# First attention: the l2 norm taken from the normalisation's variance, and the rectified square in one VectorE operation

### What is the reference?

```python
def _layernorm(x, axis=-1, eps=1e-05):
    m = jnp.mean(x, axis=axis, keepdims=True)
    v = jnp.var(x, axis=axis, keepdims=True)
    return (x - m) / jnp.sqrt(v + eps)

def _L0_attn_ref(x, w, uv_w, o_w, gamma, beta, g, res_scale):
    E, S = (256, 128)
    eps = 1e-05
    sqrt_s = math.sqrt(S)
    norm = jnp.maximum(jnp.linalg.norm(x, axis=-1, keepdims=True), eps)
    xn = x / norm * g
    uv = jax.nn.silu(xn @ uv_w)
    u, v, base = (uv[..., :E], uv[..., E:2 * E], uv[..., 2 * E:])
    qk_base = base[:, :, None, :] * gamma + beta
    q, k = (qk_base[:, :, 0, :], qk_base[:, :, 1, :])
    qk = jnp.einsum('bms,bns->bmn', q, k)
    ...
    qk = qk + w[idx][None, :, :]
    kernel = jnp.square(jax.nn.relu(qk / sqrt_s))
    out = u * jnp.einsum('bmn,bne->bme', kernel, v)
    out = out @ o_w
    return x * res_scale + out

h = h + _L0_attn_ref(_layernorm(h, axis=-1), ...)   # first attention
h = h + _L0_ffn_ref(_layernorm(h, axis=-1), ...)    # product keys, top 16 of 64 twice, per head
h = h + _L1_attn_ref(_layernorm(h, axis=-1), ...)
h = h + _L1_ffn_ref(_layernorm(h, axis=-1), ...)    # experts, top 1
```

### Which lines change?

The normalisation of the first attention no longer hands its scaled result to a second round of squares and sums. A second root is taken of the same PSUM variance, times 128 and without the epsilon, as `spreadn`: the root of 128 times the variance. VectorE multiplies it by the normalisation's reciprocal (`unitn`), bounds it below (`unitc`), inverts it (`unitr`), and TensorE gathers that into the even PSUM banks, out of which the centred values have been copied. The `ones` matrix and its load go away. In the attention, `max(b, 0) * b` on VectorE replaces the rectification on ScalarE and the square on GpSimd; the factor 1/128 that the rectification held as the root of 1/128 goes into the gate.

```diff
@@ -104,7 +104,7 @@
     "tokw": ("tokw",),
     "pat": ("pat",),
     "tok": ("ident", "centre64", "wq", "w3", "pos"),
-    "gau": ("centre", "mean", "ones", "back", "uvw", "relpos", "ow"),
+    "gau": ("centre", "mean", "back", "uvw", "relpos", "ow"),
     "keys": ("mean64", "blk32", "down", "identb", "up"),
     "block": ("qkv", "rope", "headmask", "wo", "w1", "w2"),
     "moe": ("wr", "br", "order", "sortb", "sortf", "mw2"),
@@ -178,7 +178,6 @@
         gres = view(arena3, 8 * Q, 2, Q)
         vtok = view(arena3, 10 * Q, 2, 4, 2 * P)[0:SEQ]
         biased = view(arena3, 10 * Q + 16 * P, 2, 4, SEQ)[0:SEQ]
-        relu = view(arena3, 12 * Q + 16 * P, 2, 4, SEQ)[0:SEQ]
         sd, pt = (view(arena3, EXPERTS * 4 * P + 2 * HEADS * SEQ * k, 2, HEADS, SEQ)[0:SEQ] for k in range(2))
         kern = view(arena3, 14 * Q + 16 * P, 2, 4, SEQ)[0:SEQ]
 
@@ -209,6 +208,7 @@
         hjob = view(arena6, 2 * P, 2, 4, P)
         vaug = view(arena5, 0, IMAGES, HEADS, HD + 1)[0:SEQ]
         qg, kg, base = (view(arena6, 2 * Q * k, 2, Q) for k in range(3))
+        spreadn, unitn, unitc, unitr = (view(arena6, Q * k, Q) for k in range(4))
         restq, restsq = (view(arena6, 4 * P * k, 4, HEADS, REST) for k in range(2))
         pe_ = view(arena6, 0, 2, HEADS, SEQ)[0:SEQ]
 
@@ -477,12 +477,6 @@
                 pool.wait_ge(sem("tok_rec"), c + 1)
                 pool.tensor_tensor(gact[:, c, :], gnum[:, c, :], grec[:, c, :], ALU.mult).then_inc(sem("tok_tanh"), 1)
 
-            for c in range(4):
-                pool.wait_ge(sem("gau_relu"), c + 1)
-                pool.tensor_tensor(kern[:, c % 2], relu[:, c % 2], relu[:, c % 2], ALU.mult) \
-                    .then_inc(sem("gau_kernel"), 1)
-
-
             def rest_queries():
 
                 pool.wait_ge(sem("q_ln"), 16)
@@ -643,13 +637,13 @@
                 act.activation(gexp[:, c, :], B[:, c, 0:CHUNK], ACT.Exp, bias=bn[:, 0:1]).then_inc(sem("tok_exp"), 1)
 
 
-            ln_scalar(act, LN_GAU)
-            for c in range(4):
-                act.wait_ge(sem("ln_done"), 4 * LN_GAU + c + 1)
-                act.activation(quarter(sq, c), quarter(xn, c), ACT.Square).then_inc(sem("l2_squared"), 1)
-            for c in range(4):
-                act.wait_ge(sem("l2_sum"), c + 1)
-                act.activation(dev[:, c * SEQ:(c + 1) * SEQ], B[:, 2 * c + 1, 0:SEQ], ACT.Sqrt) \
+
+            warm(act, ACT.Sqrt, LN_GAU)
+            for c in range(4):
+                ln_square(act, LN_GAU, c)
+            for c in range(4):
+                ln_deviation(act, LN_GAU, c)
+                act.activation(spreadn[:, c * SEQ:(c + 1) * SEQ], B[:, 2 * c + 1, 0:SEQ], ACT.Sqrt, scale=float(P)) \
                    .then_inc(sem("l2_norm"), 1)
             warm(act, ACT.Silu, 6)
 
@@ -667,16 +661,9 @@
                                    B[0:SEQ, k + (3 if pr == 0 else 0), :].rearrange("p (i n) -> p i n", i=2),
                                    ACT.Silu).then_inc(sem("gau_vtok"), 1)
 
-            def gau_relu(c):
-                act.wait_ge(sem("gau_biased"), c + 1)
-                act.activation(relu[:, c % 2], biased[:, c % 2], ACT.Relu, scale=float(1.0 / np.sqrt(np.float32(P)))) \
-                   .then_inc(sem("gau_relu"), 1)
-
             for c in range(0, 4, 2):
                 gau_silu(c)
                 gau_silu(c + 1)
-                gau_relu(c)
-                gau_relu(c + 1)
 
 
             ln_scalar(act, LN_KEYS)
@@ -986,13 +973,18 @@
 
 
             loaded(pe, "centre")
-            ln_tensor(pe, LN_GAU, h, "tok_h", lambda c: c + 2)
-            for c in range(4):
-                pe.wait_ge(sem("l2_squared"), c + 1)
-                spread(pe, "ones", sq, c * Q, SEQ, 2 * c + 1).then_inc(sem("l2_sum"), 1)
-            for c in range(4):
-                pe.wait_ge(sem("l2_steps"), 2 * c + 2)
-                gathered(pe, inv[:, c * SEQ:(c + 1) * SEQ], SEQ, 2 * c + 1).then_inc(sem("l2_inverse"), 1)
+            for c in range(4):
+                pe.wait_ge(sem("tok_h"), c + 2)
+                ln_centre(pe, c, h)
+            for c in range(4):
+                ln_variance(pe, LN_GAU, c)
+            for c in range(4):
+                pe.wait_ge(sem("l2_norm"), c + 1)
+                ln_back(pe, LN_GAU, c)
+            for c in range(4):
+                pe.wait_ge(sem("ln_out"), c + 1)
+                pe.wait_ge(sem("l2_inverted"), c + 1)
+                gathered(pe, unitr[:, c * SEQ:(c + 1) * SEQ], SEQ, 2 * c).then_inc(sem("l2_inverse"), 1)
 
             def gau_in(c):
                 k = 4 * (c % 2)
@@ -1528,16 +1520,27 @@
             tok_tokens(3)
 
 
-            ln_vector(dve, LN_GAU, xn)
-            for c in range(4):
-                at = slice(c * SEQ, (c + 1) * SEQ)
+            strip = [slice(c * SEQ, (c + 1) * SEQ) for c in range(4)]
+            for c in range(4):
+                ln_copy(dve, LN_GAU, c, xn)
+            for c in range(4):
+                ln_invert(dve, LN_GAU, c)
+            for c in range(4):
                 dve.wait_ge(sem("l2_norm"), c + 1)
-                dve.tensor_scalar(dev[:, at], dev[:, at], 1e-5, None, ALU.max).then_inc(sem("l2_steps"), 1)
-                dve.wait_ge(sem("l2_steps"), 2 * c + 1)
-                dve.reciprocal(inv[:, at], dev[:, at]).then_inc(sem("l2_steps"), 1)
+                dve.wait_ge(sem("ln_inverse"), 4 * LN_GAU + c + 1)
+                dve.tensor_tensor(unitn[:, strip[c]], spreadn[:, strip[c]], inv[:, strip[c]], ALU.mult) \
+                   .then_inc(sem("l2_steps"), 1)
+            for c in range(4):
+                dve.wait_ge(sem("l2_steps"), c + 1)
+                dve.tensor_scalar(unitc[:, strip[c]], unitn[:, strip[c]], 1e-5, None, ALU.max).then_inc(sem("l2_steps"), 1)
+            for c in range(4):
+                ln_scale(dve, LN_GAU, c, xn)
+                dve.wait_ge(sem("l2_steps"), c + 5)
+                dve.reciprocal(unitr[:, strip[c]], unitc[:, strip[c]]).then_inc(sem("l2_inverted"), 1)
             for c in range(4):
                 dve.wait_ge(sem("l2_inverse"), c + 1)
-                dve.scalar_tensor_tensor(quarter(x2, c), quarter(xn, c), col("g"), B[:, 2 * c + 1, 0:Q],
+                dve.wait_ge(sem("ln_done"), 4 * LN_GAU + c + 1)
+                dve.scalar_tensor_tensor(quarter(x2, c), quarter(xn, c), col("g"), B[:, 2 * c, 0:Q],
                                          ALU.mult, ALU.mult).then_inc(sem("l2_done"), 1)
             loaded(dve, "relpos")
 
@@ -1554,12 +1557,18 @@
                                   L["relpos"][:, :].unsqueeze(1).to_broadcast([SEQ, 4, SEQ]), ALU.add) \
                    .then_inc(sem("gau_biased"), 1)
 
+            def gau_square(c):
+
+                dve.wait_ge(sem("gau_biased"), c + 1)
+                dve.scalar_tensor_tensor(kern[:, c % 2], biased[:, c % 2], 0.0, biased[:, c % 2], ALU.max, ALU.mult) \
+                   .then_inc(sem("gau_kernel"), 1)
+
             def gau_gate(c):
                 u, k = c % 2, 4 * (c % 2)
                 for blk in range(2):
                     dve.wait_ge(sem("gau_mixed"), 2 * c + blk + 1)
-                    dve.tensor_tensor(uo[:, u, blk, :], B[:, k + (1, 3)[blk], 0:Q], ug[:, u, blk, :], ALU.mult) \
-                       .then_inc(sem("gau_uo"), 1)
+                    dve.scalar_tensor_tensor(uo[:, u, blk, :], B[:, k + (1, 3)[blk], 0:Q], 1.0 / P, ug[:, u, blk, :],
+                                             ALU.mult, ALU.mult).then_inc(sem("gau_uo"), 1)
 
             def gau_add(c):
                 u, at = c % 2, c * Q
@@ -1573,7 +1582,9 @@
                 gau_qk(c)
                 gau_qk(c + 1)
                 gau_bias(c)
+                gau_square(c)
                 gau_bias(c + 1)
+                gau_square(c + 1)
                 gau_gate(c)
                 gau_gate(c + 1)
                 gau_add(c)
@@ -2039,7 +2050,6 @@
     out["pos"] = np.stack([np.sin(ang), np.cos(ang)], axis=-1).reshape(PATCHES, P).T.astype(f)
     out["centre"] = (np.eye(P) - 1.0 / P).astype(f)
     out["mean"] = np.full((P, 32), 1.0 / P, f)
-    out["ones"] = np.ones((P, 32), f)
     row, feat = np.arange(P)[:, None, None], np.arange(P)[None, None, :]
     out["back"] = (row == 32 * np.arange(4)[None, :, None] + 8 * (feat // 32)).astype(f)
     out["uvw"] = a["L0_attn_uv_w"]
```

### What did one profiled run look like?

How to read it: one execution, slowest core, us unless ns; L and a number is a source line. 1 busy time by engine, 2 the same in 40 slices (tenths; PEclk the granted TensorE clock), 3 DMA queues, 4 the chain that set the end, 5 groups by cost and what they waited for, 6 DMA issues and landing times.

```text
span 590.0 us, 9895 instructions
## 1 busy us (share of the span) xinstructions
PE 401.7 (68%) x2871; PEld 348.1 (59%) x2871; DVE 382.1 (65%) x2207; ACT 271.9 (46%) x668; POOL 119.4 (20%) x154
## 2 busy tenths in 40 slices
PE   3579998994206584848475354999998897464635
PEld 3467786894206373737455354977886776354635
DVE  4963355649999999999999945155774154432322
ACT  3143325747265847374666558005553443132312
POOL 0100000010103140403121221016530000435352
PEclk9879779958555856666575657579997988588888
DMA  8600000000000000000000000300000001202010
GB/s 264 239 2 2 0 1 1 1 1 2 1 1 2 1 2 1 0 0 0 0 0 1 1 1 1 142 1 1 0 0 1 1 2 31 78 21 53 23 39 10
DMA packets 8028, 13.65 MB, mean 23 GB/s; under 512 B 2798, under 2 KB 5802, under 8 KB 7609
## 3 DMA queue, kind: packets, MB, share of 16 engines
q1 hardware_dynamic: 6713, 10.58, 5.5%
q0 software_dynamic: 1280, 2.64, 1.8%
HBM read 11.61 MB, written 2.11 MB: 23 GB/s over the span
## 4 chain that ended last, share of the span: by engine, by line
DVE 40%; PE 40%; ACT 7%; issue 5%; DMA 4%; POOL 1%; POOLq 0%; DVEq 0%; SPq 0%; ACTq 0%
PE PS L380 6%; DVE arena L1623 4%; DVE pk_iu L1637 4%; DMA arena<-scratch_dram,jfrom 4%; DVE pk_iu L1622 4%; DVE pk_raw L1630 3%; DVE arena L1663 3%; PE PS L1274 3%; DVE pk_raw L1614 2%; PE PS L1410 2%; PE PS L1153 2%; PE PS L1260 2%; PE PS L389 2%; PE PS L1422 2%; ACT arena L777 2%
## 5 line engine op out<-in xcount | busy, mean ns | idle before, releaser
L1153 PE MATMUL PS<-arena 128*128 128x48 bf16 x520 | 54.1, 284 | 66.3 <-ACT arena L781 66.3
L1153 PEld LDWEIGHTS PS<-arena 128*128 128x128 bf16 x520 | 52.6, 150 | 69.5 <-issue 69.5
L1167 PE MATMUL PS<-wg,in_up 128*128 128x128 f32 (+1 forms) x192 | 46.4, 413 | 9.8 <-POOL wg L524 9.8
L1167 PEld LDWEIGHTS PS<-wg,in_up 128*128 128x128 f32 x192 | 40.5, 239 | 16.2 <-POOL wg L524 13.3
L777 ACT ACTIVATE arena<-eb,in_cols 128x256 bf16<-128x256 bf16 (+1 forms) x112 | 45.9, 497 | 2.4 <-DVE eb L1655 2.4
L380 PE MATMUL PS<-inv,in_back 128*128 128x65 f32 (+1 forms) x288 | 39.0, 294 | 7.1 <-DVE inv L432 3.7
L380 PEld LDWEIGHTS PS<-inv,in_back 128*128 128x128 f32 x288 | 36.4, 206 | 9.6 <-DVE inv L432 4.7
L781 ACT ACTIVATE arena<-arena 128x256 bf16<-128x256 bf16 (+1 forms) x112 | 35.5, 404 | 0.3
L1993 DVE TENSOR_TENSOR arena<-PS,arena 128x128 f32<-128x128 f32 x16 | 4.7, 292 | 47.0 <-PE PS L1422 46.9
L1105 PE MATMUL PS<-kbd,qt 128*128 128x256 f32 x64 | 28.3, 619 | 9.9 <-ACT qt L684 9.9
L524 POOL TENSOR_TENSOR wg<-wc,gelu 32x384 f32<-32x384 f32 (+1 forms) x28 | 26.8, 957 | 21.0 <-ACT wc L792 19.8
(11 more groups left out here) (289 smaller groups left out, 1038.5 us busy)
## 6 DMA issues: line engine op xcount, KB each, us to landing
in_mw<-in_mw_dram SPq DMA_DIRECT2D x1, 2576.0 KB
arena<-in_mw_dram SPq DMA_DIRECT2D x1, 2048.0 KB, 7.6
arena<-in_pat_dram SPq DMA_DIRECT2D x1, 1024.0 KB, 5.9
scratch_dram<-arena SPq DMA_DIRECT2D x2, 416.0 KB
arena<-in_tokw_dram SPq DMA_DIRECT2D x1, 512.0 KB, 3.9
in_w<-in_w_dram SPq DMA_DIRECT2D x2, 256.0 KB, 4.4
in_uvw<-in_uvw_dram SPq DMA_DIRECT2D x1, 320.0 KB
in_qkv<-in_qkv_dram SPq DMA_DIRECT2D x1, 320.0 KB, 3.8
```

What stands on the lines that cost most here:

```text
L1153: last = pe.matmul(B[:, 4 + g // (n // 4), at:at + 48], bt(n)[:, k, :, :, g].rearrange("p j b -> p (j b)"), aw(n)[:, :, :, k, :].rearrange ...
L1167: last = pe.matmul(B[:, bank, 0:QUAD * n], L["up"][:, a, :], wg[:, :, 0:n, a, q], start=(a == 0 and q == 0), stop=(a == EA - 1 and q == PA ...
```

### What were the times without the change?

| | |
|---|---|
| time, median of 3 runs | 588.97 us (584.49 to 589.88) |
| the profiled execution's own time | 592.25 us |
| its span in the profile | 590.0 us |
| mean granted TensorE clock | 0.753 of full |
| busy: TensorE matmul / VectorE / ScalarE / GpSimd | 401.7 / 382.1 / 271.9 / 119.4 us |
| chain that ended last, by engine | VectorE 40%, TensorE 40%, ScalarE 7%, issue 5%, DMA 4%, GpSimd 1% |

### What did the forecast say?

The prediction took the chain of waits alternating between TensorE and short handoffs, 36 to 79 us, as the bound. Savings of 1.9 (norm) + 1.3 (rectified square) = 3.2 us took 588.97 to about 585.8 us, range 581.5 to 590.0.

### Faster or slower?

Run time went up by 2.2%.

The changed kernel takes 599.86 us (596.54 to 604.42, 4 runs) against 587.87 us (584.49 to 589.88, 4 runs): 2.15% slower, ratio 1.0215, 95% interval [1.013, 1.030]. The forecast was 585.8 us with 581.5 to 590.0.

The account below looks back on a forecast made before the run.

Parts of the forecast that it names:

- The norm's gap closes, 1.9 us: First attention's normalisation: TensorE's second gather runs on without waiting, so the first projection starts at 45.1 instead of 47.0 us.
- The rectified square saves 0.64 us twice: Attention, biased scores to mix: one VectorE operation replaces 1.19 us through ScalarE and GpSimd in both pairs, 1.3 us saved.
- The gate's wider operation: Attention's gate: it grows from 0.43 to perhaps 0.48 us, but nothing is lost there.
- The clock may fall earlier or once more, and cost 5 us: TensorE's clock halves for another 10 us as its gaps close, giving about 591 us; slower by over 1% had chance 0.08.
- Nothing downstream starts without this stage's result, so what it saves arrives at the end unshrunk: Between 36 and 79 us: later work waits for this stage, so its whole 3.2 us saving should reach the end.
- Faster by over 1% with chance 0.17: Whole kernel: chance 0.17 of a gain over 1%, against 0.75 for within 1%.

### Why was the prediction wrong?

The main cause, shown: the change made VectorE's instruction stream 16 instructions longer ahead of the product-key stage's loop over tiles, and with the loop at that place VectorE stands at each of the four jumps back, for 3.4 to 3.6 us ahead of the first maximum and for 1.5 to 1.8 us behind the fourth, while its instruction queue moves code again. This is 20.4 us on the chain. The old code with nothing but 16 semaphore increments ahead of the loop lost as much: 609.0 us against 587.9, 213.6 us instead of 192.0 from the first to the last of the eight reciprocals of a tile's weights, 37 instruction packets instead of 17. The changed code with 8 increments added, its loop 24 instructions on from the old place, had 192.0 us there and 17 packets. So the profiled execution is 12.4 us longer in this way: 6.9 us gained up to the first tile's weights, 21.3 us lost in the tiles, 2.0 us gained behind them.

Point by point:

- *The norm's gap closes, 1.9 us.* Right. TensorE's second gather follows the first without a gap; from the first gather to the first projection it takes 44.42 - 37.09 = 7.3 us instead of 47.01 - 37.53 = 9.5, so 2.2 us. The prediction had TensorE standing between the gathers before; it ran the second sums there for 0.87 us, which the change leaves out as well.
- *The rectified square saves 0.64 us twice.* Right: between bias and mix 1.19 us became 0.51 us in the first pair of units, and 1.19 us (72.88 to 74.07) became 0.50 us (66.31 to 66.81) in the second. The gate's wider operation took 0.43 us, like the old one.
- *The clock may fall earlier or once more, and cost 5 us.* It went the other way. Between 34 and 84 us the granted clock was half for 18.9 us before and 11.2 us after; over three traces with the old attention (the kernel before, and the same with 16 and with 24 increments) it was 17.4 to 22.7 us, over three with the whole change (without, with 8 and with 16 increments) 2.8 to 11.2 us. The same six matmuls of a projection took 1.37 us at full clock and 2.71 us where the granted clock was 0.50, so 12 us less at half clock are about 6 us (an estimate). With the 3.6 us of the two points above this accounts for 9.6 of the 10.7 us by which the first maximum of the tiles comes earlier over the three traces each (113.9 against 124.6 us; 117.1 against 124.4 in the first pair). What made the half-clock stretches shorter was not tested; with the norm's part of the change alone they took 12.3 us and with the rectified square alone 19.6 us, one trace each, which points to the norm.
- *Nothing downstream starts without this stage's result, so what it saves arrives at the end unshrunk.* This is the step that failed: the sum had no term for code behind the attention, and there the change cost 21.3 us. The step looked at data and semaphores alone, but an edit also moves everything behind it in its engine's stream. The trace of the kernel before could not have shown the size of the loss, as its loop paid 0.2 us a jump; it did show a long loop on the engine that bounds the stage, with VectorE's added instructions in front of it.
- *Faster by over 1% with chance 0.17.* What the change is worth with the loop at a good place stays open. With 8 increments the changed code took 582.6 us against 588.1 over all executions, 0.9% less, and 2.2% less [0.8, 3.7] over the fastest three against the fastest five. With 16 increments three executions of four took 605.7 to 612.7 us. The traces of these two kernels and of each half of the change alone all hold the late stretch of about 71 us at half clock; those of the old code, with and without increments, and of the change itself do not. By their times and granted clocks 7 of 24 executions with the change or a part of it hold it, and 1 of 42 of the old code. Whether the change makes it more frequent was not tested; if it does, that costs more than the 3.2 us of the forecast, as 25 us in 7 of 24 are 7 us on average (an estimate).

Why that place and not its neighbours? What follows is an explanation that fits the runs; no run measured where a line of code ends. The pause splits the loop's sixteen maxima behind the fourth, that is, six instructions into the loop (a register operation, a wait, four maxima). The loop has 264, so 258 lie behind the split. The Trainium skill, "Advanced Engine Details and Errata", section ISA Cache, gives an engine other than TensorE two lines of 256 instructions. The Trainium skill, "Runtime: NRT & Kernel Launch", section Instruction fetch mechanics, says that a taken branch to code outside this window forces a fetch. Worked out from these figures, 6 + 256 + 2 instructions touch three lines, and the jump's target has been given up; moved 4 back, as with the norm's part alone, 10 + 254 fit into two; moved 8 on, the loop starts 2 instructions behind the split and fits again. The eight traces agree: with the loop 0, 4, 12, 24, 24 and 32 instructions on from its old place the tiles took 191.9 to 192.2 us, with it 16 on, twice, 213.3 and 213.6 us. They bracket the bad places only between 12 and 24; the edges inside were not tried. Why a jump moves five packets of 8 KB, and not four or six, stays open.

### What carries over to other kernels?

Before adding or removing instructions on an engine, look for a long rolled loop further on in that engine's stream (here one of 264 instructions): its cost can change though its code and data do not. The signs are time put down to "issue" right behind the jump, once an iteration, and more packets on the instruction queue of the page. To test it, move the loop by a few empty instructions: here 8 semaphore increments, in a stretch where VectorE waits anyway, took the tiles of the changed kernel from 213.3 to 192.0 us and the kernel from 599.9 to 582.6 us (medians of all executions, taken at different times). Whether a shorter loop body makes the place matter less was not tried. Read such a test inside the trace, between two instructions that enclose the loop: the totals here were blurred by a half-clock stretch elsewhere that is larger than the effect.

### What did the runs show that I had not expected?

- A jump back with the loop at the bad place cost 5.1 us in two parts (3.5 and 1.6 us) and came with five packets on the instruction queue.
- More instructions can be faster: 955 ahead of the loop took 599.9 us, 963 took 582.6 us.
- One scalar_tensor_tensor on VectorE, which reads one PSUM and one SBUF operand of 128x260 with a constant factor, took 0.43 us, as long as the tensor_tensor it replaced.
- TensorE, kept busier between 34 and 84 us (47.7 us instead of 45.9), was granted the full clock for longer, not shorter (38.8 us instead of 31.1).
- In the late stretch TensorE was busy for 69.8 of 72 us and was granted half the clock all the same.
